# Second stage of a two-layer token tower: dots as products and sums of eight rows, one scaling for both input norms, a sign on ScalarE

### What does this kernel compute?

```python
# layer 0, feed-forward: 64 rows of 128 elements for each token
w_down = w_down_embed[indices]
w_up = w_up_embed[indices]
x = jnp.einsum('nd,nhkd->nhk', q_tok, w_down)
x = jax.nn.gelu(x)
vals = x * jax.nn.softmax(best_s, axis=-1)
out = jnp.einsum('nhk,nhkd->nd', vals, w_up)
...
# layer 1, attention: the norm inside it comes right behind _layernorm
def rms_norm(x, gamma):
    norm = jnp.sqrt(jnp.sum(x * x, axis=-1, keepdims=True))
    x = x / jnp.maximum(norm, EPS)
    return x * DIM ** 0.5 * gamma
...
# layer 1, sparse attention: the best 16 of 512 scores of a token and head
logits = jnp.einsum('bmd,bpd->bmp', qd * scale, kd)
_, idx = lax.top_k(logits, TOPK)
...
attn = jax.nn.softmax(jnp.einsum('bmd,bmkd->bmk', q * scale, k_sel), axis=-1)
out = jnp.einsum('bmk,bmkd->bmd', attn, v_sel)
...
h = h + _L0_ffn_ref(_layernorm(h, axis=-1), ...)
h = h + _L1_attn_ref(_layernorm(h, axis=-1), ...)
h = h + _L1_ffn_ref(_layernorm(h, axis=-1), ...)
```

### Which lines change?

The dots are done for eight rows at a time: a piece with an even number multiplies eight rows with the query, broadcast over them, in place, and the next piece sums the eight products. The layer norm's variance and the sum of squares behind it (128 times the same variance) go into one tile of twice the width, through the same steps of the inverse square root; their product, with the bound kept, scales the rows once. So the squares on ScalarE and the second scaling are gone, and the steps stand in the units 5, 7, 8 and 10 instead of 5 to 10. The turned sign of the sparse maximum is computed on ScalarE just ahead of the exponential, with a wait for it in between.

```diff
         def _(act):
-            def squares_a(s, par):
-                act.wait_ge(squares, s + 1)
-                wait(act, rope_added, 8 * s)
-                for c in range(CH):
-                    nc.scalar.activation(turned[:, 0, 0:P], u_n[:, c, :], ACT.Square, accum_out=ss[:, c:c + 1]).then_inc(squares_done, 1)
-                    act.wait_ge(squares_done, CH * s + c + 1)
...
                 act.wait_ge(f_first, UNITS * s + u + 1)
                 wait(act, f_probs, UNITS * s + u - 1)
+                wait(act, f_exp, UNITS * s + u)
+                nc.scalar.activation(f_nmax[:, u % 2:u % 2 + 1], top_a[:, u % 2, 0:1], ACT.Copy, scale=-1.0).then_inc(f_turn_sign, 1)
+                act.wait_ge(f_turn_sign, UNITS * s + u + 1)
                 nc.scalar.activation(f_e[:, u % 2, :], SF[:, :], ACT.Exp,
                                      bias=f_nmax[:, u % 2:u % 2 + 1]).then_inc(f_exp, 1)
...
             def norm_a2(s, par):
-                rsqrt_start(nc, own, rstd_a[:, :], mv_a[:, :, 1], nt_a, CH, LN_EPS)
-                rsqrt_steps(nc, own, rstd_a[:, :], nt_a, CH, 1)
+
+                var = mv_a[:, :, 1]
+                v, a, _ = (nt_a[:, j, :] for j in range(3))
+                own.mark(V.tensor_scalar(v[:, 0:CH], var, LN_EPS, None, ALU.add))
+                own.then(V.tensor_scalar(v[:, CH:2 * CH], var, float(D), 1e-30, ALU.mult, ALU.max))
+                own.then(V.tensor_scalar(a.bitcast(I32), v.bitcast(I32), 1, None, ALU.logical_shift_right))
+                own.then(V.tensor_scalar(rstd_a[:, :].bitcast(I32), a.bitcast(I32), -1.0, RSQRT_SEED, ALU.mult, ALU.add))
+                rsqrt_steps(nc, own, rstd_a[:, :], nt_a, 2 * CH, 1)
 
             def norm_a3(s, par):
-                rsqrt_steps(nc, own, rstd_a[:, :], nt_a, CH, 2)
+                rsqrt_steps(nc, own, rstd_a[:, :], nt_a, 2 * CH, 2)
+                own.then(V.scalar_tensor_tensor(rstd_a[:, 0:CH], rstd_a[:, 0:CH], 1e8, rstd_a[:, CH:2 * CH], ALU.mult, ALU.min))
+
+            def norm_a4(s, par):
                 wait(dve, uf_turned, s - 1)
                 apply_norm(h_a[par], u_n, mv_a, rstd_a)
-                dve.sem_inc(squares, 1)
-
-
-            def scale_a1(s, par):
-                dve.wait_ge(squares_done, CH * (s + 1))
-                rsqrt_start(nc, own, rstd_a[:, :], ss[:, :], nt_a, CH, 0.0)
-                rsqrt_steps(nc, own, rstd_a[:, :], nt_a, CH, 1)
-
-            def scale_a2(s, par):
-                rsqrt_steps(nc, own, rstd_a[:, :], nt_a, CH, 2)
-
-            def scale_a3(s, par):
-                own.then(V.tensor_scalar(rstd_a[:, :], rstd_a[:, :], 1e8, None, ALU.min))
-                for c in range(CH):
-                    own.mark(V.tensor_scalar(u_n[:, c, :], u_n[:, c, :], rstd_a[:, c:c + 1], None, ALU.mult))
-                own.wait()
                 dve.sem_inc(u_scaled, 1)
...
                 own.mark(V.match_replace(f_s[:, pq, :], top_a[:, pq, :], SF[:, :], NEG))
-                wait(dve, f_exp, UNITS * s + u - 1)
-                own.mark(V.tensor_scalar(f_nmax[:, pq:pq + 1], top_a[:, pq, 0:1], -1.0, None, ALU.mult))
...
             def down(y, i):
                 q, g = divmod(y, GROUPS)
+                cut = slice(g * GS + 8 * (i // 2), g * GS + 8 * (i // 2) + 8)
 
                 def f(s, par):
+                    x = rows[:, cut, 0:P]
                     if i == 0:
                         dve.wait_ge(rows_in[g], 16 * GS * (LATE * s + q + 1))
-                    for j in range(g * GS + 4 * i, g * GS + 4 * i + 4):
-                        row = rows[:, j, 0:P]
-                        own.mark(V.tensor_tensor_reduce(row, row, fm[:, q, 0:P], 1.0, 0.0, ALU.mult, ALU.add, xd[:, j:j + 1]))
+                    if i % 2 == 0:
+                        own.mark(V.tensor_tensor(x, x, fm[:, q, 0:P].unsqueeze(1).to_broadcast([P, 8, P]), ALU.mult))
+                    else:
+                        own.wait()
+                        own.mark(V.tensor_reduce(xd[:, cut], x, AX, ALU.add))
                 return f
...
-            pre_a = [(5, 1, norm_a1), (6, 1, norm_a2), (7, 1, norm_a3),
-                     (8, 1, scale_a1), (9, 1, scale_a2), (10, 1, scale_a3)] \
+            pre_a = [(5, 1, norm_a1), (7, 1, norm_a2), (8, 1, norm_a3), (10, 1, norm_a4)] \
                 + [(12 + 4 * j + w, 1, rotate(j, w)) for j in range(4) for w in range(4)]
```

More of the change, by code:

```diff
@@ L1191, in layer1 @@
         mv_f = sb("mv_f", [P, CH, 2])
-        rstd_a = sb("rstd_a", [P, CH])
+        rstd_a = sb("rstd_a", [P, 2 * CH])
         rstd_f = sb("rstd_f", [P, CH])
-        ss = sb("ss", [P, CH])
-        nt_a = sb("nt_a", [P, 3, CH])
+        nt_a = sb("nt_a", [P, 3, 2 * CH])
         nt_f = sb("nt_f", [P, 3, CH])
@@ L1244, in layer1 @@
         h_loaded = sem("h_loaded")
-        squares = sem("squares")
-        squares_done = sem("squares_done")
         rope_added = sem("rope_added")
@@ L1276, in layer1 @@
         f_first = sem("f_first")
+        f_turn_sign = sem("f_turn_sign")
         f_exp = sem("f_exp")
@@ L1706, in _ @@
                      ("a", False, 1, a_ev), ("f", False, 2, f_ev)]
-            pre_a = [(8, 1, squares_a), (11, 1, turn_a)] + [(28 + c, 1, project_v(c)) for c in range(CH)]
+            pre_a = [(11, 1, turn_a)] + [(28 + c, 1, project_v(c)) for c in range(CH)]
             pre_f = [(5, -1, turn_f), (7, -1, f_q), (8, -1, f_k)]
```

### What did one profiled run look like?

One profiled execution on the slowest core, in us unless ns is written; L12 is line 12 of the kernel. 1 busy time (PEld: TensorE's weight loads), 2 busy tenths in 40 slices (PEclk: granted clock), 3 DMA queues, 4 the chain that ended last, 5 costly groups with the idle time before them and its releaser, 6 DMA issues.

```text
span 7611.5 us, 146168 instructions
## 1 busy us (share of the span) xinstructions
PE 6333.2 (83%) x43408; PEld 4240.3 (56%) x43408; DVE 6154.3 (81%) x27701; ACT 3793.4 (50%) x11186; POOL 4237.5 (56%) x4365
## 2 busy tenths in 40 slices
PE   7888878878888888787236899999999999999999
PEld 3444444444444444444224676677676776776766
DVE  6888887887888878888324699999999999999886
ACT  3445444444444444454223565565555555565542
POOL 1655555555555555556677766666666666764000
PEclk9999999989999999998667999999999999999985
DMA  1322322323323232233333322232222222322000
GB/s 50 89 84 83 88 79 86 88 76 88 86 79 89 81 86 86 79 89 88 105 107 102 100 85 85 83 88 78 80 83 81 83 82 82 92 79 62 4 3 2
DMA packets 255364, 597.81 MB, mean 79 GB/s; under 512 B 73513, under 2 KB 120749, under 8 KB 254385
## 3 DMA queue, kind: packets, MB, share of 16 engines
q0 software_dynamic: 198656, 541.33, 24.9%
q1 hardware_dynamic: 55856, 46.42, 1.9%
HBM read 568.59 MB, written 18.87 MB: 77 GB/s over the span
## 4 chain that ended last, share of the span: by engine, by line
DVE 19%; PE 16%; issue 9%; POOL 5%; ACT 1%; DVEq 0%; DMA 0%; SPq 0%; ACTq 0%; POOLq 0%
POOL rows L1437 4%; DVE rows L1874 4%; DVE f_s L1821 3%; PE SA L1509 3%; PE FO L1577 3%; DVE top_b L1828 3%; DVE f_s L1829 2%; PE AO L1518 2%; PE U L1604 2%; PE FT L1532 2%; PE AT L1532 1%; PE SF L1565 1%; DVE top_a L1816 1%; DVE a_nmax L1810 1%; DVE f_p L1838 1%
## 5 line engine op out<-in xcount | busy, mean ns | idle before, releaser
L1437 POOL DMA_INDIRECT rows<-experts_dram,fm x2048 | 2017.7, 985 | 955.0 <-issue 593.7
L435 POOL DMA_INDIRECT rows<-experts_dram,fm_of x2048 | 1965.4, 960 | 666.2 <-issue 621.0
L1661 ACT ACTIVATE a_p<-SA,a_nmax 128x512 f32<-128x512 f32 x512 | 352.5, 689 | 1274.1 <-DVE a_nmax L1810 1274.1
L1604 PEld LDWEIGHTS U<-rows,ident 128*128 128x128 f32 x4096 | 594.5, 216 | 451.2 <-issue 272.3
L1874 DVE CUSTOM_DVE_ANT_0 rows<-rows,fm 128x128 f32<-128x128 f32 x2048 | 593.5, 345 | 292.5 <-DMA rows<-experts_dram,fm 282.7
L1604 PE MATMUL U<-rows,ident 128*128 128x128 f32 x4096 | 621.5, 302 | 213.6 <-ACT rows L1702 208.9
L762 ACT ACTIVATE rows<-rows,val 128x128 f32<-128x128 f32 x2048 | 710.4, 398 | 1.8 <-DVE val L1043 1.8
L1702 ACT ACTIVATE rows<-rows,val 128x128 f32<-128x128 f32 x2048 | 647.0, 394 | 7.1 <-DVE val L1894 6.9
L1509 PE MATMUL SA<-k_t_seq,q_t_seq 64*128 64x512 f32 x1024 | 614.6, 682 | 38.0 <-ACT a_p L1661 20.5
L1565 PE MATMUL SF<-k_f_seq,q_f_seq 64*128 64x512 f32 x1024 | 642.6, 711 | 0.3 <-ACT f_e L1677 0.2
L1028 DVE CUSTOM_DVE_ANT_0 rows<-rows,fm_of 128x128 f32<-128x128 f32 x2048 | 559.1, 281 | 48.9 <-DMA rows<-experts_dram,fm_of 48.9
(11 more groups left out here) (242 smaller groups left out, 14299.5 us busy)
## 6 DMA issues: line engine op xcount, KB each, us to landing
rows<-experts_dram,fm_of POOLq DMA_INDIRECT x2048
rows<-experts_dram,fm POOLq DMA_INDIRECT x2048
mid<-rec_of SPq DMA_DIRECT2D x64, 192.0 KB, 2.1
fm_of<-mid SPq DMA_DIRECT2D x32, 192.0 KB, 2.5
pe_rows<-pe_dram SPq DMA_DIRECT2D x64, 64.0 KB, 1.8
fm<-mid SPq DMA_DIRECT2D x32, 128.0 KB
out<-h_mid_seq SPq DMA_DIRECT2D x64, 64.0 KB
hidden<-fm_of SPq DMA_DIRECT2D x32, 64.0 KB
```

The costliest lines, as they stand in the source:

```text
L435: pool.indirect_dma_start(out=rows[:, j, :], out_offset=None, in_=d["experts"], in_offset=bass.IndirectOffsetOnAxis(ap=idx_of(fm[mp])[:, j ...
L1437: pool.indirect_dma_start(out=rows[:, j, :], out_offset=None, in_=d["experts"], in_offset=bass.IndirectOffsetOnAxis(ap=fm[:, q, P + j:P + ...
L1604: m = pe.matmul(U[:, 0:P], ident[:, :], rows[:, j, P:2 * P], start=(j == 0), stop=(j == SLOTS - 1), skip_group_check=True)
```

### What were the times without the change?

| | |
|---|---|
| time, median of 3 runs | 7616.08 us (7608.62 to 7625.15) |
| the profiled execution, its own time | 7613.29 us |
| its span in the profile | 7611.5 us |
| TensorE matmul, busy | 6333.2 us (83%) |
| VectorE | 6154.3 us (81%) |
| GpSimd | 4237.5 us (56%) |
| ScalarE | 3793.4 us (50%) |
| waits of VectorE for gathered rows in the second stage's dots | 282.7 us |
| waits of VectorE for sparse scores (first maximum) | 200.1 us |

### What happened to the run time?

Change in run time: -1.2%.

The changed kernel takes 7524.67 us (median of 3 runs, 7520.53 to 7525.35) against 7616.08 us; the ratio is 0.9878 with a 95% interval of 0.9855 to 0.99. That is 91 us less; the forecast was 36 us less. The profiled execution took 7525.35 us, its span is 7523.6 us.

What follows compares the result with a forecast made beforehand. VectorE, the engine with least slack in mid second stage, was taken to bound the kernel, counting instructions start to start. +150 -136 +25 -30 +10 -55 = -36 us, so 7,580 us, range 7,520 to 7,665.

Steps and rivals of the forecast that it cites:

- the spared stalls: Second stage: custom instruction takes 1.35 instead of 0.29 us beside GpSimd's additions; one stall in each of 128, -136 us.
- the longer dots: Second stage, VectorE: product and sum take 2.28 us for eight rows, 0.6 us more, 256 times, +150 us.
- Count VectorE's instructions from start to start: Mid second stage: VectorE has least slack, 467 of 500 us busy, hardly a gap, so distance between instruction starts counts.
- The norms lose thirteen short instructions and four scalings, 55 us: Norms: thirteen dependent instructions of about 166 ns and four scalings go, two come; 16 times 3.3 us, -55 with squares' wait.
- Product and sum cost 150 us more, the stalls saved give 136 back, 25 fall on the small instructions behind: Second-stage dots: +150 for product and sum, -136 for custom-instruction stalls beside GpSimd's additions, +25 stall in small instructions behind.
- The long instructions stall beside the additions, 7,690 us: Strongest rival: long sums or products stall beside GpSimd's additions, the 136 us stay, about 7,690 us; slower overall 0.28.
- The sign, -30 on VectorE and +10 on ScalarE: Sign leaves VectorE (143 ns less overlap, 512 times, -30 us), returns on ScalarE before the exponential, mostly hidden, +10 us.

### Why the direction was right and the size wrong

**The main cause.** The change is worth 91 us, and its norm part (one chain for both norms, no squares on ScalarE, one scaling) brings that by itself: put alone into the kernel before it took 7517.04 us, 94 us less than that kernel on the same chip and no slower than the whole change with 7524.67 us. It shortens VectorE's work, and it takes away waits in four of the 32 units into which the kernel divides a sequence, units 6 to 9. With the norm part alone VectorE is busy 193.8 instead of 196.8 us for a sequence (traces, mean of 12), and in units 6 to 9 it stands idle 1.2 instead of 4.5 us. The dots alone gave 8 us (ratio 0.9988, 0.9976 to 0.9999), and with the dots alone undone the kernel took 7516.25 us: they gain nothing that can be measured beside the rest. With the sign alone undone it took 7537.67 us, 13 us more, which is not clear of the noise.

The forecast of 36 us had the direction right, and for a reason that holds: the norm part and the spared stalls are worth more than the longer dots. Two of its terms were mis-sized, the norm part and the dots.

**"Count VectorE's instructions from start to start": right for its instructions, too narrow for the time.** In the steady part VectorE's instructions do follow each other closely: it stood idle 16 of 213 us in a sequence before. But in units 6 to 9, where the sparse attention's projections and the norm meet, it waited for scores from TensorE, which in turn waited for the convolution and for ScalarE's key copies; there a sequence went from 32.97 to 28.62 us with the whole change.

**"The norms lose thirteen short instructions and four scalings, 55 us": the step that failed.** VectorE's part was right: norm instructions and the gaps and waits in their chain fell by 46 us between the first and the last unit (from the trace, 91.9 to 46.2 us, each instruction counted from the end of the one ahead). What was left out is what these steps held up elsewhere, and it was put at nothing without a reason. Of the four squares the forecast counted only VectorE's own wait for them (10.6 us in the trace before); but they stood on ScalarE ahead of the copies of the keys that TensorE's next projection needs. Four useless squares put back into the changed kernel, whose result nobody waits for, cost 26 us. And the change did not only remove steps: it moved the first short ones out of unit 6, where they delayed VectorE's convolution, which TensorE needs for its projection. With only these put back (7537.55 us, 13 us more) the wait of TensorE for the convolution went from 17.4 to 38.2 us in 12 sequences, and TensorE's clock fell to 0.50 in unit 6 in 10 of 14 sequences instead of never; the intervals overlap a little, so this price is less sure than its mechanism. The prices do not add up simply: 46, 26 and 13 make 85 us, less than the 94 of the norm part alone, but more than the 62 by which the kernel got slower when the norm part was undone beside the new dots and the new sign. So beside the other parts the forecast 55 us came close; it is the norm part alone that is worth far more. The removal brings most of it without the move: with the steps put back, the changed kernel is still 77 us faster than the kernel before on the same chip. The move without the removal, in the kernel before, changed nothing (ratio 0.9996, 0.9987 to 1.0005), since TensorE then waited for the key copies behind the squares instead, 36.4 instead of 20.1 us.

**"Product and sum cost 150 us more, the stalls saved give 136 back, 25 fall on the small instructions behind": mechanism right, sum mis-sized.** The forecast made the dots 39 us dearer; measured they were 8 us cheaper alone and 8 us dearer beside the other parts, neither clearly beyond the noise. Product and sum have the forecast 1.22 and 1.21 us, and the sums run beside GpSimd's additions without a stall. The net saving in the eight units with additions came as forecast: 4.5 us for a sequence, where the forecast's terms, divided among the units, give 4.6. The cost did not: about 4.5 us in the 24 others, 0.19 us each instead of the forecast 0.3. On VectorE alone the new dots make a sequence 0.65 us longer (192.0 to 192.65 us busy, traces without and with them beside the other parts), about 10 us for all sixteen and not 39. Four custom instructions with the last accumulator read reach 0.89 us up to the next instruction (from 5731.22 to 5732.11 us in the trace before), not 0.85, and a small gelu instruction that had 252 ns on average now has 174: before, all its 54 slow executions of some 350 ns ended together with a gather instruction of GpSimd, and after the change none was slow. The small two-operand instruction behind the sum went from 168 to 306 ns, 18 us in all rather than 25. How much of the rest lies in units where VectorE waits for TensorE anyway was not separated.

**"The long instructions stall beside the additions, 7,690 us": did not happen, and the order is why.** With the pieces one unit earlier, so that products instead of sums stood beside the additions, the kernel took 7578.22 us, 54 us more with the same instructions. The products still kept 1.22 us, because they start first; the additions stretched from 1.27 to 2.07 us and a two-operand instruction from 175 to 619 ns. So in these runs instructions of the two engines that each read two operands exclude each other, and the earlier one goes through; the sum, with one operand, takes no part. The Trainium skill, "SBUF — State Buffer", section Who interferes with whom, says the same: an exclusive lock on the shared port pair, taken by a VectorE instruction with two SBUF inputs, never by a `tensor_reduce` on trn2. The runs agree with it: 1.21 us for the sum, 1.35 instead of 0.29 us for the custom instruction.

**"The sign, -30 on VectorE and +10 on ScalarE": right for VectorE, the net not shown.** VectorE lost 31 us, and the first maximum waited 9 us more. Undoing the sign cost 13 us against the forecast 20, inside the noise.

**What stays open.** The parts don't add up: undone one by one they are worth 62, -8 and 13 us, 67 in all, of 91. The rest lies in units where VectorE waits for TensorE (5, 7 and 29). In unit 29 the clock fell 7 times before, 2 times with the norm alone, and not at all with the dots alone or in any kernel with two parts or more. So more than one part removes the same loss: the unit went from 6.9 us to 5.8 with the dots alone, and to 6.1 with the two other parts without them. No run puts back the longer chain of the inverse square root by itself, so VectorE's own share of the norm part, the 46 us, is read from the trace and not measured as time.

### What carries over to other kernels?

Price a removed step by everything that queues behind it on its own engine, not only by the wait it causes on the busiest one; the cheapest look is a run with the same step put back as useless work. Where engines hand work round in a ring, moving a step out of the way of one wait can give nothing, as here, when the next wait in the ring grows by as much. And where VectorE and GpSimd both read two operands, place the one-operand instruction beside GpSimd's work: the same instructions one unit earlier cost 54 us, stalls and later waits together.

### What was unexpected of the hardware?

TensorE's lower clock (granted 0.50, 1.2 GHz) followed idle times that were short: 2.88 us ahead of a projection was followed by 10.7 us of work at 0.50, while 1.89 us in the same place left the clock at 1.00 (2.4 GHz), and the same work took 5.8 us. So there one microsecond more of a wait on another engine cost about five on TensorE. The idle time by itself does not decide: with the norm part undone, 3.19 us in the same place left the clock at 1.00.

```profile
6220.86 1.13 PE L1490 MATMUL R<-xn_t,f_wqkv 128*128 128x512 f32 x2 [3.19 <-DVE xn_t L1803]
```

```profile
6221.00:6227.00 6.00, 6.00 (x39) 4.53 (x40) 5.77 (x15) 3.08 (x10) 0.00 (x0) 1.00 0.01 3
```

And what TensorE loses is not what the kernel loses: with only the first steps of the inverse square root put back into unit 6, 10 such falls with 89 us at the lower clock came back, and the kernel took 13 us more.
